# Layer-1 scores of two quarters of the heads together, each on 64 rows of the array

## The edit

The scores of two quarters are computed together. Each is a matmul of the 64 rows that hold its 4 heads, rows 0 to 63 into bank 2 and rows 64 to 127 into bank 3; the bias and mask matmuls follow for both. Before the first of them TensorE waits until VectorE has done both quarters of the couple before. The values follow four quarters behind the scores (three before), the ends of a pair move to other quarters, and VectorE and ScalarE follow the new order. The drain after the last pair has eight steps in place of seven.

```diff
@@ ScalarE, pair @@
                 for k in range(2 * NQ):
+                    if k in (2, 6) and not first:
+                        attended(t - 2, k // 4)
                     if k >= 2:
                         weightsT(t, k - 2)
...
-                    if k in (1, 5) and not first:
-                        attended(t - 2, k // 4)
@@ VectorE, pair @@
-                        if k in (0, 4):
+                        if k in (2, 6):
                             head_out(t - 2, k // 4)
-                        if k == 3:
+                        if k == 4:
                             dve.wait_ge(s.bo_added, 1)
-                        if k in (3, 7):
-                            residual(t - 2, before, k // 4)
+                            residual(t - 2, before, 0)
...
                 if before is not None:
+                    residual(t - 2, before, 1)
                     moments(t - 2, before)
@@ TensorE @@
-            def scores(b, k, near):
-                u, hq = k // NQ, k % NQ
-                ps = pb[2 + k % 2][:, 0:HQK]
-                cols = slice(hq * HQK, (hq + 1) * HQK)
-                ci, n = hq // 2, (b * CH + hq // 2) * 8 + (hq % 2) * HQ
-                mm(ps, qT[:, ci, u * P:(u + 1) * P], KBD[:, n:n + HQ, :].rearrange("p h k -> p (h k)"), True, False)
-                if near:
-                    for m in range(3):
-                        mm(ps, flipb[:, :], BN[:, 3 * u + m, cols], False, False)
-                ins = mm(ps, onesb[0:1 if near else 4, :], CM[0:1 if near else 4, b, cols], False, True)
-                ins.then_inc(s.s_ps, 1)
+            def scores(b, t, m, near, first=False):
+
+                u, ci = m // CH, m % CH
+                if m or not first:
+                    pe.wait_ge(s.e_sub, NQ * t + 2 * m)
+                for f in range(2):
+                    rows, n = slice(64 * f, 64 * f + 64), (b * CH + ci) * 8 + f * HQ
+                    ins = mm(pb[2 + f][:, 0:HQK], qT[rows, ci, u * P:(u + 1) * P],
+                             KBD[rows, n:n + HQ, :].rearrange("p h k -> p (h k)"), True, False)
+                for f in range(2):
+                    cols = slice((2 * ci + f) * HQK, (2 * ci + f + 1) * HQK)
+                    if near:
+                        for j in range(3):
+                            mm(pb[2 + f][:, 0:HQK], flipb[:, :], BN[:, 3 * u + j, cols], False, False)
+                    mm(pb[2 + f][:, 0:HQK], onesb[0:1 if near else 4, :], CM[0:1 if near else 4, b, cols],
+                       False, True).then_inc(s.s_ps, 1)
@@ TensorE, end_of_pair @@
-                if k < 3:
-                    heads(b, t, k + 5)
-                if k == 3:
-                    tokens_back(t, 1)
-                if k in (1, 5):
+                if k < 4:
+                    heads(b, t, k + 4)
+                if k in (0, 4):
+                    tokens_back(t, k // 4)
+                if k in (2, 6):
                     project_in(t, k // 4)
-                if k in (2, 6):
+                if k in (3, 7):
                     project(t, k // 4)
@@ TensorE, pair @@
                 for k in range(2 * NQ):
 
+                    if k % 2 == 0:
+                        scores(b, t, k // 2, near, before is None)
+                    if k == 6 and not last:
+                        queries(t + 2)
+                    if before is not None:
+                        end_of_pair(before, t - 2, k)
+                    if k >= 4:
+                        heads(b, t, k - 4)
                     if k >= 2:
                         weightsT(t, k - 2)
                     elif before is not None:
                         weightsT(t - 2, k + 6)
-                    scores(b, k, near)
-                    if k == 7 and not last:
-                        queries(t + 2)
-                    if k >= 3:
-                        heads(b, t, k - 3)
-                    if before is not None:
-                        end_of_pair(before, t - 2, k)
-                    if k == 7:
-                        tokens_back(t, 0)
...
-            for k in range(7):
+            for k in range(8):
+                end_of_pair(NB - 1, NT - 2, k)
                 if k < 2:
                     weightsT(NT - 2, k + 6)
-                end_of_pair(NB - 1, NT - 2, k)
```

## What the kernel has to compute

```python
q = proj(query, Wq, bq)      # (2, 16 heads, 1024, 16)
k = proj(key, Wk, bk)        # (2, 16 heads, 77, 16)
v = proj(value, Wv, bv)
scores = jnp.einsum('bhqd,bhkd->bhqk', q, k) * scale[None, :, None, None]
scores = scores + _rel_bias(bias_table, tq, tk)[None]
scores = jnp.where(key_padding_mask[:, None, None, :], neg, scores)
attn = jax.nn.softmax(scores, axis=-1)
out = jnp.einsum('bhqk,bhkd->bhqd', attn, v)
out = out.transpose(0, 2, 1, 3).reshape(b, tq, DIM)
out = out @ Wo + bo
```

## Where the time went without the edit

| | |
|---|---|
| time, median of 3 runs | 581.95 us (581.76 to 589.07) |
| the profiled execution: its time / its span | 579.52 us / 577.8 us |
| mean granted TensorE clock | 0.893 |
| TensorE matmuls busy over the span | 463.9 us (80%) |
| VectorE busy | 333.9 us (58%) |
| ScalarE busy | 255.1 us (44%) |
| TensorE in the chain that ended last | 66% |
| layer-1 scores are computed from / to (VectorE's first and last maximum) | 277.9 to 430.0 us |

### Profiler output for the unedited kernel

The page is one execution under the profiler, slowest core; times in us unless marked ns, Lnnn a source line. Parts: engine busy times, 40 slices in busy tenths (PEclk is TensorE's granted clock), DMA queues, the critical chain, the costliest instruction groups (busy, mean ns, idle before and its releaser), DMA issues.

```text
span 577.8 us, 8072 instructions
## 1 busy us (share of the span) xinstructions
PE 463.9 (80%) x2478; PEld 301.4 (52%) x2479; DVE 333.9 (58%) x714; ACT 255.1 (44%) x459; POOL 130.0 (23%) x151
## 2 busy tenths in 40 slices
PE   4778679999990006998999999999997259999993
PEld 3666534454440005887466666666665126776672
DVE  2288694335999797164455645555555814545552
ACT  1326245448881967011555545555455133333310
POOL 4125146103000000001962000100001073444222
PEclk9985669999996557999799999999999559999998
DMA  8900000000000001000069300000005131122000
GB/s 250 211 1 1 1 1 3 0 0 0 0 0 1 0 19 25 1 2 0 1 215 393 163 1 1 2 2 0 1 1 179 41 83 54 51 59 61 25 25 0
DMA packets 27287, 27.06 MB, mean 47 GB/s; under 512 B 11631, under 2 KB 23452, under 8 KB 27005
## 3 DMA queue, kind: packets, MB, share of 16 engines
q1 hardware_dynamic: 25053, 21.59, 12.1%
q0 software_dynamic: 2208, 5.14, 3.0%
HBM read 22.48 MB, written 5.15 MB: 48 GB/s over the span
## 4 chain that ended last, share of the span: by engine, by line
PE 66%; DVE 12%; issue 12%; ACT 5%; POOL 2%; DMA 1%; DVEq 1%; SPq 1%; POOLq 0%; ACTq 0%
PE bank L1403 53%; PE bank L1626 6%; PE bank L1450 3%; PE bank L1772 2%; PE bank L1644 1%; DVE big_g L1134 1%; ACT big_u L740 1%; DVE stat L976 1%; DVE amU L1146 1%; DVE amZ L1140 1%; ACT yT L740 1%; POOL rstd L592 1%; DVE x_rows L1050 1%; DMA gates<-in_g_ffn 1%; DVE tmp L1129 1%
## 5 line engine op out<-in xcount | busy, mean ns | idle before, releaser
L1403 PE MATMUL bank<-yT,ffn_w 128*128 x192 | 85.7, 610 | 7.0 <-ACTq L798 6.4
L1403 PE MATMUL bank<-ffn_w,big_u 128*128 128x256 f32 x192 | 43.7, 390 | 49.1 <-ACT big_u L740 49.0
L1403 PEld LDWEIGHTS bank<-ffn_w,big_u 128*128 128x128 f32 x192 | 37.4, 196 | 55.3 <-ACT big_u L740 49.8
L1403 PEld LDWEIGHTS bank<-yT,ffn_w 128*128 128x128 f32 x192 | 37.5, 196 | 54.1 <-issue 52.9
L740 ACT ACTIVATE big_u<-bank 77x512 f32<-77x512 f32 (+4 forms) x103 | 58.1, 578 | 13.6 <-PE bank L1626 8.7
L1247 DVE TENSOR_REDUCE mx<-bank 128x4 f32<-128x308 f32 x64 | 30.6, 478 | 55.6 <-PE bank L1403 55.6
L898 ACT ACTIVATE big_g<-big_g 128x308 f32<-128x308 f32 x64 | 29.4, 459 | 56.3 <-DVE big_g L1248 56.3
L1403 PE MATMUL bank<-k_blockdiag,big_g 128*128 128x308 f32 x128 | 45.8, 441 | 0.7 <-ACT yT L740 0.7
L1403 PE MATMUL bank<-big_g,yT 128*128 x92 | 44.2, 625 | 0.7 <-issue 0.7
L1403 PE MATMUL bank<-big_u,yT 128*128 x184 | 41.8, 380 | 1.6 <-DVE yT L1366 1.6
L1626 PE MATMUL bank<-ident,big_g 128*77 128x128 f32 x256 | 41.0, 284 | 0.3
(11 more groups left out here) (249 smaller groups left out, 836.9 us busy)
## 6 DMA issues: line engine op xcount, KB each, us to landing
big_g<-in_L_ffn_W SPq DMA_DIRECT2D x1, 4096.0 KB, 16.9
big_u<-in_L_ffn_W SPq DMA_DIRECT2D x1, 4096.0 KB, 26.4
x_rows<-in_x SPq DMA_DIRECT2D x2, 1024.0 KB, 7.0
ffn_w<-in_L_ffn_b SPq DMA_DIRECT2D x1, 2048.0 KB, 24.9
tmp<-bias_by_distance SPq DMA_DIRECT2D x2, 616.0 KB, 5.0
token_rows<-x_rows SPq DMA_DIRECT2D x1, 1032.0 KB, 7.5
tmp<-in_L_ffn_b SPq DMA_DIRECT2D x1, 1024.0 KB, 5.3
token_rows<-x_rows SPq DMA_DIRECT2D x1, 774.0 KB, 9.3
```

The costliest lines, as they stand in the source:

```text
L1403: return pe.matmul(out_, lhsT=lhsT, rhs=rhs, start=first, stop=last)
```

## Forecast, written ahead of the run

The prediction took TensorE's order of work to bound layer-1 attention: 17 us saved on scores, less 2 us for stalls and 1 us for drain, gives 14 us, 582 to 568 us, range 562 to 578.

## Timing with the edit

Slower: a run takes 4.7% more time than it did.

The changed kernel takes 610.26 us (median of 10 runs), the kernel before 581.35 (10 runs): a ratio of 1.0471, 95% interval 1.0421 to 1.052. The forecast was 568.

What follows compares the result with a forecast made beforehand.

Steps and rivals of the forecast that it cites:

- TensorE is the limit, so its order of work is the time: Layer-1 attention: TensorE is busy 18.92 of 19.05 us in a pair of tiles, VectorE 10.91, ScalarE 10.20.
- The two row halves overlap and save 0.54 us in each couple of quarters, 17 us: Score matmuls: 64-row parts in different array halves cut a couple from 1.24 to about 0.70 us, over 32 couples.
- the rival: Score matmuls: row halves don't overlap, four instructions take 1.24 us as before; 583 to 585 us with stalls and drain.
- Stalls come only where VectorE is late, 2 us in all: Between couples: VectorE's 1.91 us of bank reads hide narrowly behind 2.5 us of TensorE work; 2 us taken off for stalls.
- One microsecond for the longer drain after the last pair: End of the layer-1 attention: 1 us taken off the saving for the longer drain.
- The clock: Layer-1 attention: TensorE's busy time in a pair was taken at full clock; no clock loss was among the terms.
- the other side of the forecast: Strongest way to the other side: row halves don't overlap at all, score matmuls keep 1.24 us a couple; 583 to 585 us.

## Looking back

### Why the prediction was wrong

**The main cause.** The change puts the next pair's scores directly behind the last weight transposes of a pair, and leaves ScalarE's bias-add of the next pair's queries behind two copies, the first of which waits for those same transposes. So TensorE stands still for 1.9 to 2.0 us before each of 7 pairs (13.7 us), and after six of these seven waits its granted clock falls to 0.50. Moving that one ScalarE step ahead of the two copies took the kernel from 610.26 to 572.67 us. With TensorE kept busy in the wait by four matmuls that nobody reads, and the queries as late as ever, the kernel took 588.63 us, and the granted clock was 1.00 in all pairs but the first. The traces divide 38.7 us between the changed kernel and the one with early queries: 12.4 us of waiting, 19.7 of half clock behind the waits, and 6.6 of half clock in the first pair, where no late queries had come before it. This last part is not explained by the queries, and it can be chance.

**TensorE is the limit, so its order of work is the time: held only with the queries in time.** With them in time it is busy 17.20 of 17.31 us of a pair. In the change as made, each pair had 2.0 us in which it stood still.

**The two row halves overlap and save 0.54 us in each couple of quarters, 17 us: right in kind, too large.** The scores of a couple went from 1.24 to 0.72 us. But with 128 rows in the same new order, four score instructions in a row, they take 1.14, which also corrects the forecast of the rival (1.24 as before if the halves did not overlap); no run shows why four in a row are cheaper than two and two. And the score matmuls begin 0.60 us after the start of the transposes before them (369.58 to 370.18) where full rows begin after 0.50 (376.69 to 377.19). The halves are worth 0.33 us a couple, 1.31 a pair. The times agree: 583.65 us with full rows and 572.67 with halves, both with early queries, 10.4 us apart by their ratios to the kernel before. The Trainium skill, TensorE: Matmul & The Clock Gate, Part 3: Packing small matmuls — row/col tiling, states that matmuls with fewer than 128 rows, placed in different tiles of the array, can run at the same time. The trace agrees that they overlap: 1.14 us became 0.72, though not half of it.

**Stalls come only where VectorE is late, 2 us in all: this is the step that failed.** I went through what VectorE must do between two couples, and it does hide, except for one wait of 1.7 us in the first pair. The stalls that came were ScalarE's: 13.7 us of waits for the queries, and 19.7 us of half clock behind them. I never listed the other semaphores ahead of TensorE's scores. One of them is for the queries. In the kernel before, ScalarE waited 1.60 us for the query matmuls, and TensorE had a value group and two groups of transposes left before it needed the result; the change moved every one of those behind the scores.

**One microsecond for the longer drain after the last pair: too small.** From the first score matmul of the last pair to the router's first transposes the kernel before took 26.84 us (411.33 to 438.17) and the one with early queries 28.37 (401.40 to 429.77), though its pairs are 1.74 us shorter: the drain costs about 3. With full rows and early queries the same way takes 29.42 us, with pairs 0.43 us shorter than before, which gives 3 too. The halves and the new order gained 11.5 us ahead of that (135.03 to 123.57 us, from the first pair's first score to the last pair's, early queries against the kernel before); the longer last stretch leaves 9.9 of it, and not 14. That the kernel with early queries comes within 5 us of the forecast 568 is in part luck: the new order brought 0.43 us a pair that the sum did not have, and the first pair's half clock was short in that trace.

**The clock was not in the sum: a term put at nothing.** I took the full clock of the stage before as given. In the loop pairs it was 1.00 where TensorE had no gap, and the change made gaps. That is why the other side of the forecast, 583 to 585 us for halves that don't overlap, lay far below 610: it had no mechanism by which untouched work becomes slower.

### What to carry to other kernels

When a change moves an engine's work ahead, list every semaphore that the moved work waits on, and for each find where its producer stands in the other engine's fixed order and what lies ahead of it there; the price of a misplaced step of 0.83 us was some 32 us here, by the traces. Where TensorE works without gaps at full clock, count a new gap at more than its length: here seven waits, 13.7 us together, cost some 20 us more by the clock. Price concurrent halves of the array against full matmuls in the same order, not against the old order.

### What the runs showed of the hardware that was not expected

- Idle stretches of TensorE of 1.9 to 2.0 us, once in each pair, were enough in six of seven cases to bring the granted clock down to 0.50 (1.2 of 2.4 GHz), and the fall comes when TensorE is at work again: it stood still until 391.67, and the window from 392 to 394 has 0.70 and the next 0.50. The clock is back at 1.00 in the window from 404. The other falls were of other lengths, and the pair from 325.29 follows a wait of 1.97 us and ran at 1.00 throughout. With the same engine kept busy in the waits (0.2 us idle) no loop pair fell below 1.00.
- In its half-clock stretches the transposes of a weight group, untouched work, are slow enough to raise the mean of their matmuls from 284 to 328 ns; in the new order with early queries it is 287. On this page it is a quick sign that part of the loss is one of clock and not of order.
- The first pair ran at half clock for very different lengths: from about 277 to 283 us in the kernel before, 282 to 285 with early queries, and 277 to 297 in the change, by windows of 2 us. No run shows what decides it, and between the last two it makes some 6.6 us.
- Seven float32 matmuls of 256 columns are 14 instructions and ran for 3.1 us, 0.22 us each; in a quick estimate the number of instructions has to be counted, not that of the matmuls.
